# An eight-core chain of four state-space layers: other sums and another order in the head that reads x

### What does this kernel compute?

```python
def _gn(v, G=32, eps=1e-5):
    B_, C_, H_, W_ = v.shape
    g = v.reshape(B_, G, C_ // G, H_, W_)
    m = jnp.mean(g, axis=(2, 3, 4), keepdims=True)
    s = jnp.var(g, axis=(2, 3, 4), keepdims=True)
    return ((g - m) / jnp.sqrt(s + eps)).reshape(v.shape)

def _forward(x, ...):                      # the block of one layer, on _gn(x)
    xp = x.reshape(B, C, 3, H // 3, 3, W // 3).mean(axis=(3, 5))
    tok = xp.reshape(B, C, 9).transpose(0, 2, 1)
    tok = tok @ pe_w + pe_b
    h = (tok - mu) / jnp.sqrt(var + LN_EPS) * ln_g + ln_b
    xz = h @ in_w
    ...                                    # convolution, gates, scan over the 9 tokens
    out = y @ out_w
    out = out.transpose(0, 2, 1).reshape(B, C, 3, 3)
    return jax.image.resize(out, (B, C, H, W), method='bilinear')

x = x + _forward(_gn(x), ...)              # four times
```

### Which lines change?

The head no longer makes the folds along y and x. VectorE adds rows of x in a tree, 2304, 1152 and 576 results for an image, reduces the last along x to the nine pooled sums, and turns them to modes for groups of 3, 3, 1 and 1 images. TensorE adds the eight rows at each end of the image with falling weights (`ramp`, made by GpSimd), 16 matmuls of 192 columns and two more for the outermost blocks, where it had 16 of 288 columns. ScalarE copies these ends to `nodes`, which lies in two buffers of the layers (`drive`, `weighed`). `rm` is made from `nodes` by VectorE in `resized_modes`, which stands in layer 0 behind the writing of `pn`. The energy of x comes straight from its squares in `stat`; the energy of `rm` is taken off once, for layer 1 and later (`start_esum`), and its sum stands between the first and the second group of tokens of layer 0. The clearing of `pn` and `raw_h` moves from VectorE to GpSimd. In the head 9 units of weights are issued, the other 6 at the start of the layers; `vec` is issued behind the second unit and `spread` behind the small weights.

```diff
-            for i in range(B):
-                if i >= 2:
-                    pe.wait_ge(ysum_full, i - 1)
-                v = slot(big, i % SLOTS).rearrange("p (c jg k w) -> p c jg k w", c=CHUNKS, k=4, w=W)
-                for c in range(CHUNKS):
-                    pe.wait_ge(x_full[i][c], 16)
-                    for k in range(4):
-                        ins = pe.matmul(sums[:, i % 2, c, 0:JC * 6 * W], con[:, C_ID:C_ID + P], v[:, c, :, k, :],
-                                        start=(k == 0), stop=(k == 3))
-                ins.then_inc(x_summed, 1)
+            pe.wait_ge(ramp_ready, 8)
+            for i in range(B):
+                v = slot(big, i % SLOTS).rearrange("p (j h w) -> p j h w", h=H, w=W)
+                for n in range(2):
+                    js = slice(n * CJ // 2, (n + 1) * CJ // 2)
+                    out = ends[:, (2 * i + n) % 8, 0:CJ // 2 * 2 * W].rearrange("p (j e w) -> p j e w", e=2, w=W)
+                    for c in range(n * CHUNKS // 2, (n + 1) * CHUNKS // 2):
+                        pe.wait_ge(x_full[i][c], 16)
+                    ...
+                    for k in range(8):
+                        h = 4 + k
+                        rows = v[:, js, h:H - h:H - 1 - 2 * h, :]
+                        pe.matmul(out, ramp[:, k, :], rows, start=(k == 0), stop=False)
+                    pe.wait_ge(fours_ready, fours_made(i, (n + 1) * CJ // 2))
+                    pe.matmul(out, con[:, C_ID:C_ID + P], fours[:, i % 2, js, 0:groups:groups - 1, :],
+                              start=False, stop=True).then_inc(ends_made, 1)
...
-            moments(*STAT_GROUPS[0])
-            for g, (lo, hi) in enumerate(STAT_GROUPS):
-                along_y(g, lo, hi)
-                if g < len(STAT_GROUPS) - 1:
-                    moments(*STAT_GROUPS[g + 1])
-                along_x(g, lo, hi)
-                ...
+            def pooled_rows(i):
+                for q, (lo, hi) in enumerate(pieces(i)):
+                    ...
+                    pair = dve.tensor_tensor(two, v[:, :, 0:2 * W], v[:, :, 2 * W:4 * W], ALU.add)
+                    ...
+                    dve.tensor_tensor(four, two[:, :, 0:W], two[:, :, W:2 * W], ALU.add).then_inc(fours_ready, 1)
+                    ...
+                    o.link(dve.tensor_tensor(eight, four[:, :, 0, :], four[:, :, 1, :], ALU.add))
+                    o.done(dve.tensor_reduce(pools[:, i, js].rearrange("p j t -> p (j t)"),
+                                             eight.rearrange("p r (x w) -> p (r x) w", w=W // G3), AX.X, ALU.add))
+                    total = nodes[i][:, js, 2, :]
+                    o.link(dve.tensor_tensor(total, eights[:, js, 0, :], eights[:, js, 1, :], ALU.add))
+                    o.done(dve.tensor_tensor(total, total, eights[:, js, 2, :], ALU.add))
+            for i in range(B):
+                pooled_rows(i)
+                for lo, hi in POOL_GROUPS:
+                    if hi == i + 1:
+                        pooled_modes(lo, hi)
...
-            for v in (pn, esum, raw_h):
-                o.done(dve.memset(v[:, :, TOK:TP], 0.0))
-            o.wait()
-            dve.sem_inc(zeroed, 1)
...
+            def resized_modes():
+                r, q = ends_x[:].rearrange("p i t -> p (i t)"), crossed[:].rearrange("p n t -> p (n t)")
+                z = turned[:].rearrange("p i t -> p (i t)")
+                rows = B * CJ * G3
+                near = r[:, 0:2 * rows].rearrange("p (r e) -> p r e", e=2)
+                modes_x = q[:, 0:rows * G3].rearrange("p (r k) -> p r k", k=G3)
+                some = rows // QG
+                for h in range(QG):
+                    at = slice(h * some, (h + 1) * some)
+                    v = nodes[h].rearrange("p (r w) -> p r w", w=W)
+                    ends = [v[:, :, k:W - k:W - 1 - 2 * k] for k in range(W // 2)]
+                    o.link(dve.tensor_tensor(near[:, at], ends[0], ends[1], ALU.add))
+                    o.done(dve.tensor_reduce(modes_x[:, at, 0], v, AX.X, ALU.add))
+                    for k in range(2, W // 2):
+                        o.link(dve.scalar_tensor_tensor(near[:, at], ends[k], 1 - (k - 1.5) / 4, near[:, at], ALU.mult, ALU.add))
+                ...                              # three operations of 384 elements
+                o.done(dve.tensor_tensor(yz[:, :, 0], f[:, :, 0], f[:, :, 1], ALU.subtract))
+                o.link(dve.tensor_tensor(f[:, :, 0], f[:, :, 0], f[:, :, 1], ALU.add))
+                o.link(dve.scalar_tensor_tensor(yz[:, :, 1], f[:, :, 0], 1.5, f[:, :, 2], ALU.mult, ALU.subtract))
+                for y, src in ((0, f[:, :, 2]), (1, yz[:, :, 0]), (2, yz[:, :, 1])):
+                    ins = dve.tensor_tensor(rv[:, :, :, y, :], src.rearrange("p (b j) k -> p b j k", j=CJ),
+                                            rs[:, y].unsqueeze(1).unsqueeze(1).broadcast_to([P, B, CJ, G3]), ALU.mult)
+                ...
+            def start_energy():
+                dve.wait_ge(rm_squared, 1)
+                dve.tensor_reduce(start_esum[:, 0:TOK], sq[:].rearrange("p j k -> p k j"), AX.X, ALU.add, negate=True
+                                  ).then_inc(start_ready, 1)
...
                 for g, (lo, hi) in enumerate(PEG):
+                    if l == 0 and g == 1:
+                        start_energy()
...
             for l in range(LAYERS):
                 group_norm(l)
                 if l == 0:
+                    resized_modes()
                     dve.wait_ge(cleared, 1)
                 tokens(l)
```

More of the change, by code:

```diff
@@ L35 @@
 TP = 128
[L38 to L41, removed]
+POOL_GROUPS = ((0, 3), (3, 6), (6, 7), (7, 8))
+POOL_MOST = max(hi - lo for lo, hi in POOL_GROUPS)
+PIECES = {0: 2, B - 1: 4}
 QB = 4
@@ L170, in link, with to_modes @@
         self.wait()
[L173 to L193, removed]
-    o.wait()
[L195 to L209, removed]
+def to_modes(eng, o, src, dst, spare):
+    o.done(eng.tensor_tensor(spare, src(0), src(2), ALU.add))
+    o.link(eng.tensor_tensor(dst(1), src(0), src(2), ALU.subtract))
+    o.done(eng.tensor_tensor(dst(0), spare, src(1), ALU.add))
+    return o.done(eng.scalar_tensor_tensor(dst(2), src(1), -2.0, spare, ALU.mult, ALU.add))
 def to_points(eng, o, src, dst):
@@ L266, in row, with statistics, pieces, fours_made @@
         return self.out_d[l, k - PE_UNITS - IN_UNITS]
-def statistics(nc, sb, ps, sem, x, con_d, con, vec_d, vec, vec_full, spread_d, spread, spread_full, big, w_full, weights, pm, rm, sm, energy):
+def statistics(nc, sb, ps, sem, x, con_d, con, vec_d, vec, vec_full, big, w_full, weights, nodes, pm, sm, stat):
     half, quarter = SLOT // 2, SLOT // CHUNKS
-    most = max(hi - lo for lo, hi in STAT_GROUPS)
-    wide = most * CJ
+    groups = H // 4
+    ramp = sb("ramp", [P, 8, P], F32)
     junk = sb("junk", [P, half], BF16)
[L275 to L283, removed]
+    twos = sb("twos", [P, CJ * groups * 2 * W], F32)
+    fours = sb("fours", [P, 2, CJ, groups, W], F32)
+    eights = sb("eights", [P, CJ, G3, W], F32)
+    pools = sb("pools", [P, B, CJ, T], F32)
+    along = sb("along", [P, POOL_MOST * CJ, T], F32)
+    modes = sb("modes", [P, POOL_MOST * CJ, T], F32)
+    spare = sb("spare", [P, POOL_MOST * CJ, G3], F32)
     sumsq = sb("sumsq", [P, B, 2], F32)
+    ends = ps("ends", [P, 8, 512], F32)
     x_full = [[sem(f"x_full{i}_{c}") for c in range(CHUNKS)] for i in range(B)]
     con_full = sem("st_con_full")
-    sm_zero = sem("sm_zero")
-    x_done, staged = sem("x_done"), sem("staged")
-    x_moments = sem("x_moments")
+    ramp_ready, sm_zero = sem("ramp_ready"), sem("sm_zero")
     x_squared = sem("x_squared")
-    x_summed = sem("x_summed")
-    ysum_full = sem("ysum_full")
-    y_read = sem("y_read")
+    fours_ready, x_paired = sem("fours_ready"), sem("x_paired")
+    ends_made, ends_kept = sem("ends_made"), sem("ends_kept")
     own_d = sem("st_dve_own")
     xv = x.rearrange("b (p j) h w -> b p (j h w)", p=P)
+    def pieces(i):
+        n = PIECES.get(i, 1)
+        return [(k * CJ // n, (k + 1) * CJ // n) for k in range(n)]
+    before = [sum(len(pieces(k)) for k in range(i)) for i in range(B)]
+    def fours_made(i, hi):
+        return before[i] + [b >= hi for _, b in pieces(i)].index(True) + 1
     with nc.Block() as block:
@@ L312, in _ @@
                         sp.dma_start(con[:], con_d).then_inc(con_full, 16)
-            sp.dma_start(vec[:].rearrange("p l n -> p (l n)"), vec_d).then_inc(vec_full, 16)
-            sp.dma_start(spread[:], spread_d).then_inc(spread_full, 16)
-            for n in range(RING):
+            for n in range(EARLY):
                 k = ring(n)[0] // SLOT_UNITS
@@ L345, in _, with keep_ends @@
             act.preload_act_table_set("natural_log_exp_and_others")
[L347 to L360, removed]
+            def keep_ends(i):
+                act.wait_ge(ends_made, 2 * (i + 1))
+                for n in range(2):
+                    js = slice(n * CJ // 2, (n + 1) * CJ // 2)
```

(198 more changed lines are left out.)

49 lines of the change are left out of this document (23 added, 26 removed).

### What does the profiler show before the change?

How to read it: one execution, slowest core, us unless ns; L and a number is a source line. 1 busy time by engine, 2 the same in 40 slices (tenths; PEclk the granted TensorE clock), 3 DMA queues, 4 the chain that set the end, 5 groups by cost and what they waited for, 6 DMA issues and landing times. The chain is left out here.

```text
span 788.7 us, 9286 instructions; the slowest of 8 cores (771.1 to 788.7 us)
## 1 busy us (share of the span) xinstructions
PE 591.8 (75%) x3176; PEld 416.4 (53%) x3176; DVE 607.5 (77%) x1143; ACT 299.9 (38%) x912; POOL 149.2 (19%) x90
## 2 busy tenths in 40 slices
PE   6996019995878899949889999598899939772230
PEld 4775019984223799712259998132699823231100
DVE  2889982789996457999952569998547899948991
ACT  3766120247671014586220145861204477410000
POOL 0000000204542010245400203444002145410000
PEclk9998559998899799969867888688899969975555
DMA  8999926964587598629657765376699426879999
GB/s 263 324 330 322 336 81 189 266 187 160 147 254 209 157 280 240 166 76 278 200 165 205 230 167 160 106 250 209 165 271 282 154 90 162 239 197 317 360 358 325
DMA packets 35103, 175.06 MB, mean 222 GB/s; under 512 B 3248, under 2 KB 3376, under 8 KB 35056
## 3 DMA queue, kind: packets, MB, share of 16 engines
q1 hardware_dynamic: 30832, 155.60, 65.6%
q10 hardware_dynamic: 4224, 18.87, 6.7%
HBM read 155.59 MB, written 18.87 MB: 221 GB/s over the span
## 5 line engine op out<-in xcount | busy, mean ns | idle before, releaser
L723 PE MATMUL acc<-big,ys 128*72 128x512 f32 x384 | 194.6, 667 | 70.9 <-DVE zs L1182 47.0
L987 POOL TENSOR_TENSOR weighed<-st,c_wide 128x1152 f32<-128x1152 f32 x48 | 126.9, 2644 | 253.0 <-DVE st L1244 146.2
L723 PEld LDWEIGHTS acc<-big,ys 128*72 128x72 f32 x384 | 59.1, 159 | 203.4 <-issue 114.6
L928 ACT ACTIVATE dA<-delta,neg_a 128x64 f32<-128x64 f32 x576 | 140.6, 334 | 40.6 <-DVE delta L1196 20.3
L1244 DVE TENSOR_TENSOR_SCAN st<-dA,drive 128x1152 f32<-128x1152 f32 x48 | 122.4, 2551 | 0.3 <-issue 0.3
L672 PE MATMUL mm<-pn,big 128*128 128x128 f32 x768 | 99.3, 299 | 10.2 <-DVE pn L1069 10.2
L672 PEld LDWEIGHTS mm<-pn,big 128*128 128x128 f32 x768 | 98.7, 215 | 11.3 <-issue 11.3
L710 PE MATMUL acc<-hid,big 128*128 128x128 f32 x576 | 77.0, 296 | 0.0
L710 PEld LDWEIGHTS acc<-hid,big 128*128 128x128 f32 x576 | 73.5, 210 | 1.7 <-issue 0.4
L338 PE MATMUL sums<-big,con 128*128 128x288 f32 x256 | 65.3, 420 | 7.0 <-DMA con<-con_dram 7.0
L694 PE MATMUL mm<-raw_h,big 128*128 128x128 f32 x576 | 68.7, 283 | 0.0
(11 more groups left out here) (168 smaller groups left out, 690.7 us busy)
## 6 DMA issues: line engine op xcount, KB each, us to landing
big<-outw_dram SPq DMA_DIRECT2D x64, 768.0 KB, 5.5
big<-inp_dram SPq DMA_DIRECT2D x48, 768.0 KB, 5.6
big<-pe_dram SPq DMA_DIRECT2D x32, 768.0 KB, 6.4
big<-x_dram SPq DMA_DIRECT2D x32, 576.0 KB, 20.8
big<-x_dram SPq DMA_DIRECT2D x5, 2304.0 KB, 12.1
out_dram<-big ACTq DMA_DIRECT2D x5, 2304.0 KB, 10.0
xa_more<-x_dram SPq DMA_DIRECT2D x3, 2304.0 KB, 21.4
out_dram<-xa_more ACTq DMA_DIRECT2D x3, 2304.0 KB, 15.2
```

The lines of the kernel that those rows point to most:

```text
L723: ins = pe.matmul(acc[0:TOK, c, :], ys[:, m, :], w, start=(m == 0), stop=(m == KI - 1))
L928: ins = act.activation(dA[:, n % 2, s, :].rearrange("p (b t) -> p b t", t=T)[:, :, 1:T], d, func, bias=bias, scale=neg_a[:, l, a:a + 1])
L987: pool.tensor_tensor(weighed[:, m % 2].rearrange("p t n -> p n t"), st[:], c_wide[:], ALU.mult).then_inc(weighted, 1)
```

### How fast was the old version?

| | us |
|---|---|
| time before, median of 2 runs | 800.93 (800.57 to 801.29) |
| the profiled execution's own time | 790.49 |
| its span on the slowest core (core 4) | 788.7 |
| spans of the eight cores | 771.1 to 788.7 |
| busy in the span: PE / DVE / ACT / POOL | 591.8 / 607.5 / 299.9 / 149.2 |

### What did the forecast say?

VectorE was taken to set the end of the head; 800.9 us, less 37 gained at pn, plus 4.5 given back before the tokens' end, made 768 us, 8 in 10 between 757 and 780.

### What happened to the run time?

Faster: a run takes 4.9% less time than it did.

| | us |
|---|---|
| time after, median of all runs timed | 760.65 (745.45 to 787.59) |
| kernel before in the same comparison, median | 788.69 (779.21 to 803.65) |
| ratio after to before | 0.951, 95% interval 0.941 to 0.962 |
| the whole change in a later comparison: ratio | 0.963, interval 0.953 to 0.973 |

The change makes the kernel faster. In the later comparison it took 744.5 and 745.1 us in its two fastest runs (754.5 and 755.2 in the other two), against 775.1 to 778.1 in the five fastest of before, 32 us less; in the first comparison the fastest are 745.5 and 746.4 against 779.2 to 780.5, 34 us less.

A forecast was written before the change was run, and what follows sets the result against it.

The forecast's parts named there:

- the level from which the gain was taken off: Whole kernel before the change: 800.9 us, the starting term of the sum 800.9 - 37 + 4.5.
- The end of the head: VectorE in the head: some 6 us an image, done near 76 us (75 to 80), pn complete near 82.5.
- The strongest objection: Head and modes: strided reads of x and nodes cost twice as much per element; about 815 us; slower overall given 0.02.
- What is given back: Between pn and layer 0's tokens: resized modes take 15 to 18 us; tokens end 27.5 to 30.5 after pn, losing 3 to 6.
- The energy sum: Layer 0's tokens: sum of rm's energy, about 2.4 us, goes into 3.2 us of VectorE idleness before the second group.

### Why the gain was foreseen and the time was not

**The main cause.** (pn is the normalized pooled input, from which TensorE makes the tokens' products.) VectorE's folds of the last images set the end of the head. They ran from 84.9 to 108.0 us, with VectorE's own reads of x done at 75 and TensorE done at 72. The kernel before, core 4, VectorE's first and last fold of the last images and TensorE's last sums of x:

```profile
84.85 0.76 DVE L175 TENSOR_TENSOR st_tmp<-ymom 128x576 f32<-128x576 f32 x1
...
107.72 0.30 DVE L208 SCALAR_TENSOR_TENSOR xout<-st_tmp 128x144 f32<-128x144 f32 x1
```

```profile
59.77 12.53 PE L338 MATMUL sums<-big,con 128*128 128x288 f32 x51
```

With these folds alone left out of the kernel before, it took 753.8 us instead of 776, 22 us of the 32 that the whole change gains. The rest, read from the traces and not from a run of its own, comes from less VectorE work on the images ahead of them, and from 4 us less between the head's end and pn (6.1 us instead of 10.0), where the three clearings and the energy sums stood. 36.1 us are gained at pn; about 5 are given back before the mean of layer 0's tokens.

**The step that failed: the level from which the gain was taken off.** The forecast took 33 us from 800.9 us, the median of two runs, and gave 768 us with a range of 757 to 780. That first term of the sum was 25 us too high. The kernel before takes 775 to 780 us in its fastest runs of three comparisons, and the level of 801 us came back in a run where four cores had a granted clock of 0.78 and the other four 0.84. The traced run beforehand had already shown it: 790.5 us in all, four cores at 786 to 789 us with a clock of 0.82 and four at 771 to 775 with 0.85. The changed kernel takes 744.5 to 746.4 us in its fastest runs, below the whole range; the median over all its runs, 760.65, lies in it. From 776, the same gain would have given 743.

**The end of the head: right, 2 us early.** Foreseen were some 6 us of VectorE for an image and an end near 76 (75 to 80); measured were 6.2 us and 77.7. The last image is cut in four pieces, which took 8.9 us (67.04 to 75.91), 2.7 more than an image in one. pn was to be complete at 82.5 and was at 83.9.

**The strongest objection: wrong.** It held that strided reads might cost twice as much. The tree's reads of x, in runs of 24 elements, took 2.56 us for 2304, and its last stage 0.76 for 576, where an addition of 576 in the old folds took 0.75. The reads of the nodes (the weighted end rows, from which the resized modes are made) did cost more, 0.84 us for an addition of 384 elements against 0.56 for those of 384 in runs of three, half more and not double. The 17.5 us of the resized modes lie in the foreseen 15 to 18.

**What is given back: right in size, with one part not seen.** A loss of 3 to 6 us by the tokens' end was foreseen; it came 29.3 us behind pn instead of 24.6 (25.4 in a second trace of before), 4 to 5 us. Up to the mean of the tokens, 32.3 us pass instead of 27.4, 4.9 us. The part that was missed: TensorE, which had gone through its products without a pause, now waits 4.11 us for the tokens, and its next 20 records took 3.27 us (up to 4.47 on other cores) where without the wait they took 2.39. With the resized modes left out the mean came 5.5 us earlier and the kernel took 736.9 and 741.6 us instead of 744.5 and 745.1, which shows that they lie on the path.

**The energy sum: not hidden.** The sum of the resized modes' energy was to go into the 3.2 us of idle time ahead of the second group of tokens. But the resized modes had used that time up, so its 2.2 us lay on the path. Moved behind the third group of tokens, where it still holds up the mean by 1.1 us, it left the kernel at 741.4 us instead of 744.5; the mean came 2.7 us earlier (median of eight cores). Part of that is the clock: on seven of the eight cores TensorE's wait fell to 1.2 to 1.9 us and its next 20 records to 2.39. The two additions were costed as if each had the old idle time to itself; the range of 3 to 6 held them both only because it was wide.

**TensorE and the loads: all but off the path.** With TensorE's old number of columns given back to the changed kernel it took a median of 745.7 us instead of 744.8. With the last folds left out of the kernel before, the time fell by 22 us while the weights were still landing.

**What stays open.** Why the same wait of TensorE costs more on one core than on another is not shown. The energy sum was not tried behind the mean. The moves of 6 units of weights and of the clearings were not tried alone.

### What carries over to other kernels?

Before a gain is taken off a measured time, set that time beside the span and the granted clock of each core: two runs that agree within 0.1% can both be 3% above what the kernel takes with all cores alike. Work moved into an engine's idle time must be summed over all that is moved there: 17.5 and 2.2 us went into 11.2 and 3.2, and the second found nothing left. When an engine's tail is shortened, look at which engine's pause is made by the new order. And read a stage on all cores before an effect is called absent: with the energy sum moved, the slowest core was the only one on which TensorE's records stayed slow.

### What did the hardware show that was not expected?

TensorE's pace after a short pause doesn't follow from the length of the pause. In the head of the whole change, on core 6:

```profile
41.43 0.66 PE L320 MATMUL ends<-fours,con 128*128 128x192 f32 x2 [3.09 <-DVE fours L378]
41.88 4.42 PE L318 MATMUL ends<-big,ramp 128*128 128x192 f32 x16
...
62.94 0.59 PE L320 MATMUL ends<-fours,con 128*128 128x192 f32 x2 [2.01 <-DVE fours L378]
63.37 2.76 PE L318 MATMUL ends<-big,ramp 128*128 128x192 f32 x16
```

Behind a wait of 3.09 us sixteen records took 4.42 us at a mean granted clock of 0.62, behind one of 2.01 us 2.76 us at 1.00. Later, ahead of the last tokens, the eight cores of this trace waited 3.46 to 4.27 us, and the next twenty records took 3.27 us behind 4.11, 4.02 behind 3.46 and 4.47 behind 4.27; with TensorE's old load given back six cores waited 4.27 us each and took anything from 3.25 to 4.45. In the kernel with the energy sum moved seven cores waited 1.16 to 1.91 us and took 2.39, and the eighth waited 2.14 and took 4.02. The granted clock, where these stretches are read alone, is one of two levels:

```profile
78.00:82.00 4.00, 0.61 (x2) 0.50 (x2) 2.35 (x9) 2.69 (x7) 3.04 (x9) 0.50 1.04 344
...
110.50:116.00 5.50, 5.42 (x35) 5.42 (x36) 2.66 (x16) 0.23 (x1) 0.00 (x0) 0.73 1.00 331
```

It is 0.50 (1.2 GHz) at 78 to 82 us, where TensorE had waited 3.29 us and then worked 0.61 of the 4, and a mean of 0.73 over the stretch that begins with the twenty slow records, so part of it at 1.2 and part at 2.4 GHz. The Trainium skill ("TensorE: Matmul & The Clock Gate", the section on what's actually happening) says that an idle TensorE falls to half rate; the trace agrees with its 0.50. With the energy sum moved, the stretch from 107.5 to 110.8 us has 1.00 on core 6, and on core 7 the one from 109 to 114 has 0.66. So a saving of 2 us in TensorE's pause also saved the slow records behind it on seven cores, and on the eighth, which then was the slowest, it did not. With no pause at all, as without the resized modes, they took 2.39 to 2.40 us on every core.
